# Down weights requested as soon as a batch's sums are stored, the first batch's down products in two free banks, and a wait moved into the first expert step

## The chip, the cores and the metric

The kernel runs on one core of a Trainium2 chip. The metric is the device time of one execution in microseconds (us), as the median of three runs; a profiled execution of the same program gives the trace. Five engines work side by side, each on its own list of instructions, and wait for each other through semaphores: PE (TensorE, matrix products), ACT (ScalarE), DVE (VectorE), POOL (GpSimd) and SP (SyncE, which here issues most of the transfers). PEld is PE's loading of weights.

## The reference

A decoder layer on x of 4 batches of 512 rows of 256: an exponentially decayed sequence mix, a cross attention, and a feed-forward block with one shared expert and eight routed ones, of which every row takes the best two. In short:

```python
x = x + tanh(mix(silu(ln(x) @ W_in.T + b_in)) @ W_out.T + b_out)
x = x + softmax(masked(Q K.T / 16)) @ V                # Q from ln(x), K and V from ctx
f = ln(x)
shared = (silu(f @ sg.T) * (f @ su.T)) @ sd.T
scores, idx = top_k(sigmoid(f @ router.T + bias), 2); scores /= scores.sum()
routed = sum over the two experts e of f's row: score * (silu(f @ gate[e]) * (f @ up[e])) @ down[e]
x = x + shared + routed
```

All of it is float32; 2048 rows in all, hidden width 512.

## The kernel before

The change touches the last third of the kernel, from the end of attention on.

**Shared expert.** PE does it batch by batch (`shared`, t = 0 to 3). Per batch there are four pieces i of the hidden width: `shared_up(t, i)` writes gate and up products of a piece into banks 2 and 4 (i even) or 3 and 5 (i odd), in split single precision (three products for one); ACT applies silu (`shared_silu`), DVE multiplies (`shared_hidden`). Then `shared_down(t, q)` makes the down products of the batch's four row tiles q, each in a bank of its own (`down_bank`), and DVE adds each to x in place (`shared_sum`, which counts up `s_x3`). For batch 0 all four row tiles use banks 6 and 7 alternately, so tiles 2 and 3 wait for the sums of tiles 0 and 1. For batches 1 and 2, tiles 2 and 3 use banks 0 and 1; for batch 3, banks 4 and 5.

**Routing.** While PE works on batch 0, DVE computes each row's two experts and its slot in a list sorted by expert, and then which expert each tile of 128 slots belongs to (`tile_exp`, the lines at L853 to L856). POOL then sends all rows to their slots in DRAM: 32 scatters (`indirect_dma_start` at L411) of 128 rows, first choice then second choice, in four groups of eight; each group waits for a column of weights that DVE copies (`weight_column`), and the columns of the second choice can only be copied when the scatters of the first choice have landed. Those two copies stand in DVE's list amid the work on batch 1.

**Expert weights.** Between the pieces of batches 1 to 3, ACT and DVE split each routed expert's gate and up weights into a high and a rest part (`weights_high`, `weights_rest` at L865). The down weights `ew_down` have no room of their own until late: they take the memory of `rows_all` (experts 0 to 3, free when the scatters have landed) and of `x` (experts 4 to 7: expert 4 + t lies where batch t of x was).

**SP's queue**, in order: store x's batches 0, 1, 2 into `sums` as each is complete (`begin_sums`); wait for all scatters; load the rows of the first six expert tiles; load the down weights of experts 0 to 3, then 4 to 6 (each waits until its batch of x is stored); store batch 3; load expert 7; then a row load per tile as slots come free.

**Routed experts.** 39 tiles of 128 rows. Per tile PE turns the rows (`rows_turn`), makes `gate` and `up` in split precision, turns the hidden product (`hidden_turn`) and makes `down`; `step` interleaves two tiles. Ahead of the first step PE makes tile 0's gate and up, then waits for all of x's sums and for seven experts' down weights (`s_dn`). The rows of tile 0 are turned between the ups and the downs of batch 3. Steps run in loops of six (`Fori`). POOL adds each tile's weighted result to `sums` (L420), and at the end SP copies `sums` to the output.

Of the kernel before, what the change touches and what calls it, by code (L numbers as in the profile page):

```python
# [14 lines left out]
B, S, D = 4, 512, 256  # L15
E, I = 8, 512
DC = D // P
IC = I // P
QT = S // P
# [21 lines left out]
def decoder_layer(nc, a, out):  # L41
    ctx = ExitStack()
    with ctx:
# [220 lines left out]
        @block.sync  # L264
        def _(sp):

            def context(t):
                sp.dma_start(ctxT[t], chunked(a["ctxT"][t])).then_inc(s_ctx[t], 16)

            def rows_of(t):  # L270
                sp.dma_start(x[:, t * QT:(t + 1) * QT, :], x_dram[:, t * QT:(t + 1) * QT, :]).then_inc(s_x[t], 16)

            sp.dma_start(w1["w_k"], chunked(a["wkT"])).then_inc(s_w["w_k"], 16)
            context(0)
            rows_of(0)
            sp.dma_start(w1["w_v"], chunked(a["wvT"])).then_inc(s_w["w_v"], 16)
            sp.dma_start(w1["w_in"], chunked(a["w_inT"])).then_inc(s_w["w_in"], 16)
            context(1)
            sp.dma_start(w1["w_out"], chunked(a["w_outT"])).then_inc(s_w["w_out"], 16)
            rows_of(1)  # L280
            sp.dma_start(w1["w_q"], chunked(a["wqT"])).then_inc(s_w["w_q"], 16)
            for t in range(2, B):
                context(t)
                rows_of(t)
            for i, w in enumerate(("sh_gateT", "sh_upT")):
                sp.dma_start(sh_gu[:, i, :].rearrange("p (c n) -> p c n", c=DC), chunked(a[w])).then_inc(s_shw, 16)
            sp.dma_start(sh_down[:, :, :], chunked(a["sh_downT"])).then_inc(s_shw, 16)

            sp.wait_ge(s_zero, 2)
            sp.dma_start(slot_in.rearrange("(t p) c -> p t c", p=P),  # L290
                         pad_row[:, :].unsqueeze(1).to_broadcast([P, SLOT_TILES, ROW])).then_inc(s_zeroed, 16)
            sp.dma_start(sums[B * S:, :], pad_row[:, 0:D]).then_inc(s_begun[B], 16)


            for t in range(1, B):
                sp.wait_ge(s_vp, 2 * t)
                load_gate_up(sp, t - 1)

            def stage(g):
                if g >= 2:  # L300
                    sp.wait_ge(s_fill, g - 1)
                sp.dma_start(mask_tile[:, g % 2, :], mask_dram[g * P:(g + 1) * P, :]).then_inc(s_mt[g % 2], 16)

            sp.wait_ge(s_vp, 2 * B)
            stage(0)
            stage(1)
            load_gate_up(sp, B - 1)
            for g in range(2, NT):
                stage(g)

            sp.wait_ge(s_pv, NT)
            for e in range(E // 2, E):
                load_gate_up(sp, e)

            def begin_sums(t):
                sp.wait_ge(s_x3, QT * (t + 1))
                sp.dma_start(sums[t * S:(t + 1) * S, :].rearrange("(q p) d -> p q d", p=P),
                             x[:, t * QT:(t + 1) * QT, :]).then_inc(s_begun[t], 16)

            for t in range(B - 1):  # L320
                begin_sums(t)

            def load(j, r):
                i = RING * j + r
                sp.dma_start(slot_row[r][:, :], slot_in[bass.ds(i * P, P), :]).then_inc(s_sl[r], 16)  # L325

            def load_again(j, r):
                i = RING * j + r

                sp.wait_ge(s_slT, i - RING + 1)  # L330
                sp.wait_ge(s_added, 16 * (i - RING) + 16)
                load(j, r)

            for sent in s_sent[0] + s_sent[1]:
                sp.wait_ge(sent, 16 * NT // 2)
            for r in range(RING):
                load(0, r)
            for e in range(E // 2):
                load_down(sp, e)
            for t in range(B - 1):  # L340
                sp.wait_ge(s_begun[t], 16)
                load_down(sp, E // 2 + t)
            begin_sums(B - 1)
            sp.wait_ge(s_begun[B - 1], 16)
            load_down(sp, E - 1)
            with sp.Fori(1, SLOT_TILES // RING) as j:
                for r in range(RING):
                    load_again(j, r)
            for r in range(SLOT_TILES % RING):
                load_again(SLOT_TILES // RING, r)  # L350

            sp.wait_ge(s_added, 16 * SLOT_TILES)
            sp.dma_start(out.rearrange("b s d -> (b s) d"), sums[0:B * S, :]).then_inc(s_out, 16)
            sp.wait_ge(s_out, 16)
# [250 lines left out]
        def _(dve):  # L605
# [176 lines left out]
                                        ALU.mult).then_inc(s_shid, 1)  # L782

            def shared_sum(t, q):
                down_bank = 6 + q % 2 if q < 2 or t == 0 else 2 + q if t == B - 1 else q - 2
                dve.wait_ge(s_sdn, QT * t + q + 1)
                nc.vector.tensor_tensor(x[:, t * QT + q, :], bank[down_bank][:, 0:D], x[:, t * QT + q, :],  # L787
                                        ALU.add).then_inc(s_x3, 1)
# [5 lines left out]
            def then(ins):  # L794
                steps[0] += 1
                ins.then_inc(s_route, 1)
                dve.wait_ge(s_route, steps[0])
# [52 lines left out]
            for half in range(2):  # L850
                weight_column(0, half)

            then(tt(tile_past[:, :, :], upto[0:1, :, NT].unsqueeze(1).to_broadcast([1, SLOT_TILES, E]),  # L853
                    tile_start[:, :, :], ALU.is_le))
            then(nc.vector.tensor_reduce(tile_exp_f[:, :], tile_past[:, :, :], AX.X, ALU.add))
            ts(tile_exp[:, :], tile_exp_f[:, :], float(E - 1), None, ALU.min).then_inc(s_texp, 1)  # L856

            for q in range(2):
                shared_sum(0, q)
            feat_split(1)  # L860
            for q in range(2, QT):
                shared_sum(0, q)
            def weights_rest(e):
                dve.wait_ge(s_wh, e + 1)
                nc.vector.tensor_tensor(ew_rest[:, e, :], gate_up(e), ew_high[:, e, :], ALU.subtract).then_inc(s_wr, 1)  # L865
# [58 lines left out]
        def _(pe):  # L924
# [139 lines left out]
            def shared_up(t, i, begun):  # L1064
                if begun or i >= 2:

                    pe.wait_ge(s_shid, IC * t + max(i - 1, 0))
                if i == 0:
                    pe.wait_ge(s_fr, t + 1)
                for w, k in enumerate((2, 4)):  # L1070
                    def cols_of(part, c):
                        return part[:, w, c * I + i * P:c * I + (i + 1) * P]

                    ins = sum_over(bank[k + i % 2][:, :],
                                   [p for c in range(DC) for p in (
                                       (cols_of(sh_high, c), feat_high[:, c, :]),
                                       (cols_of(sh_high, c), feat_rest[t][:, c, :]),
                                       (cols_of(sh_rest, c), feat_high[:, c, :]))])
                ins.then_inc(s_sgu, 1)

            def down_bank(t, q):

                if q < 2 or t == 0:
                    return 6 + q % 2
                return 2 + q if t == B - 1 else q - 2

            def shared_down(t, q, chunks):
                for i in chunks:  # L1090
# [4 lines left out]
            def shared(t, begun, todo):  # L1095
                for i in todo:
                    shared_up(t, i, begun)
                if t == B - 1:
                    rows_turn(0, 0, False)
                if t == 0:  # L1100
                    pe.wait_ge(s_both, 1)
                    mm(bank[0][:, 0:NT * E], before[:, :], picks, start=True, stop=True)
                    mm(bank[1][:, 0:NT * E], ones[:, 0:P], picks, start=True, stop=True).then_inc(s_rank, 1)

                pe.wait_ge(s_shid, IC * t + IC - 1)
                if begun:
                    pe.wait_ge(s_x3, QT * t)
                for q in range(2):
                    shared_down(t, q, range(IC - 1))
                pe.wait_ge(s_shid, IC * t + IC)  # L1110
                for q in range(2):
                    shared_down(t, q, range(IC - 1, IC))
                for q in range(2, QT):
                    if t == 0:
                        pe.wait_ge(s_x3, QT * t + q - 1)
                    shared_down(t, q, range(IC))


# [61 lines left out]
            up(0, e)  # L1180

            pe.wait_ge(s_x3, NT)
            pe.wait_ge(s_dn, 16 * (E - 1))

            def step(j, r, last):
                i = RING * j + r
                par = r % 2
                if last >= 1:
# [5 lines left out]
                hidden_turn(i, par)  # L1194
                if last >= 1:
                    up(1 - par, e_next)
                down(i, par, e)


            without_last = (LAST_FROM - 1) // RING  # L1200
            with pe.Fori(0, without_last) as j:
                for r in range(RING):
                    step(j, r, 2)
            pe.wait_ge(s_wr, E - 1 + IC)
# [40 lines left out]
```

## Time and profile before

| | us |
|---|---|
| median of three runs (lowest, highest) | 478.29 (477.62, 479.37) |
| the profiled execution | 477.77 |
| its span, first to last instruction | 476.0 |
| PE busy | 436.1 (92%) |
| DVE busy | 215.9 (45%) |
| ACT busy | 155.4 (33%) |
| POOL busy | 129.6 (27%) |

The span is what the trace covers; the 1.8 us between it and the execution's time lie outside the trace. All times below are us from the span's start. Busy shares are averages over stages with different limits; the granted clock of TensorE was 0.975 of full speed over the span.

### The profile page before, as it was taken

To read this page: it belongs to the slowest core of one execution; us is meant where nothing else is said; L and a number is where in the kernel's file an instruction comes from. 1 tells how busy PE (TensorE), PEld (TensorE's weight loads), DVE (VectorE), ACT (ScalarE), POOL (GpSimd) and SP (SyncE) were. 2 spreads that over 40 slices of the span, in tenths; PEclk is the share of its full clock that TensorE was granted. 3 is DMA by queue.
4 is the path that set the end of the run, shared out by engine and by line. 5 is a ranking of instruction groups with operands and counts; after the bars stand their busy time and mean duration, and the time that the engine had idled before them with its cause. 6 is when DMAs were issued, how large, how long until landed. Compare 5 with 4: busy or idle time off the path is not lost.

```text
span 476.0 us, 6469 instructions
## 1 busy us (share of the span) xinstructions
PE 436.1 (92%) x1978; PEld 337.6 (71%) x1979; DVE 215.9 (45%) x519; ACT 155.4 (33%) x294; POOL 129.6 (27%) x125
## 2 busy tenths in 40 slices
PE   4979999989999999799996999999999999999970
PEld 1564665556777777687884888888888888888850
DVE  2644656538767658474572353233323323323310
ACT  1422232456555545234250332222222223222210
POOL 2121212201101010687710142232233223223230
PEclk9997999999999999999998899999999999999995
DMA  7999022000000045324368133233332323323225
GB/s 236 395 331 280 6 83 99 11 11 13 12 17 17 2 136 217 113 78 145 127 191 286 28 57 55 44 55 50 52 55 45 55 50 49 55 45 55 26 30 187
DMA packets 37460, 45.23 MB, mean 95 GB/s; under 512 B 3360, under 2 KB 30752, under 8 KB 37408
## 3 DMA queue, kind: packets, MB, share of 16 engines
q1 hardware_dynamic: 29440, 35.34, 23.1%
q0 software_dynamic: 7152, 9.34, 11.9%
q10 hardware_dynamic: 848, 0.28, 0.3%
q8 instruction: 12, 0.20, 0.2%
q14 instruction: 8, 0.07, 0.0%
HBM read 28.24 MB, written 18.82 MB: 99 GB/s over the span
## 4 chain that ended last, share of the span: by engine, by line
PE 58%; issue 19%; POOL 9%; DVE 5%; DMA 3%; ACT 2%; SPq 2%; POOLq 1%; DVEq 0%
PE bank L929 51%; POOL slot_in L411 8%; PE bank L1163 4%; DMA ew_down<-in_down_w 2%; PE bank L1142 2%; DMA early<-in_ctxT 1%; SPq L261 1%; PE bank L936 1%; DVE st L616 1%; DVE work L664 1%; ACT L538 1%; POOL rs L380 1%; POOL x L387 1%; SPq L325 1%; DMA slot_in<-rows_all,slot 1%
## 5 line engine op out<-in xcount | busy, mean ns | idle before, releaser
L420 POOL DMA_INDIRECT sums<-work x39 | 62.0, 1589 | 163.3 <-ACT work L580 160.9
L903 DVE COPY work<-bank 128x512 f32<-128x512 f32 x39 | 27.0, 691 | 110.1 <-PE bank L1163 110.1
L929 PE MATMUL bank<-ew_high,row_high 128*128 x156 | 72.6, 466 | 4.4 <-issue 4.4
L929 PE MATMUL bank<-ew_down,work 128*128 x312 | 73.8, 379 | 0.9 <-DVE work L903 0.9
L929 PEld LDWEIGHTS bank<-ew_down,work 128*128 128x128 f32 x312 | 59.0, 189 | 10.6 <-issue 1.1
L929 PE MATMUL bank<-ew_high,row_rest 128*128 x156 | 62.3, 400 | 0.0
L929 PE MATMUL bank<-ew_rest,row_high 128*128 x156 | 62.2, 399 | 0.0
L580 ACT ACTIVATE work<-bank,work 128x256 f32<-128x256 f32 x39 | 18.5, 474 | 116.8 <-PE bank L929 116.8
L380 POOL TENSOR_TENSOR rs<-mv,minus_half 128x1 f32<-128x1 f32 (+1 forms) x24 | 16.8, 701 | 114.5 <-DVE mv L624 114.5
L411 POOL DMA_INDIRECT slot_in<-rows_all,slot x32 | 37.9, 1184 | 27.3 <-DVE rows_all L848 17.8
L929 PE MATMUL bank<-work,early 128*128 128x512 f32 x64 | 32.0, 646 | 6.1 <-DVE work L664 5.2
L929 PEld LDWEIGHTS bank<-ew_high,row_high 128*128 128x128 f32 x156 | 29.9, 192 | 9.4 <-issue 4.9
L573 ACT ACTIVATE work<-bank 128x512 f32<-128x512 f32 x39 | 23.3, 598 | 38.7 <-PE bank L929 38.7
L899 DVE TENSOR_TENSOR work<-work,bank 128x512 f32<-128x512 f32 x39 | 26.8, 687 | 19.6 <-PE bank L929 19.6
L929 PEld LDWEIGHTS bank<-ew_high,row_rest 128*128 128x128 f32 x156 | 29.7, 191 | 7.0
L929 PEld LDWEIGHTS bank<-ew_rest,row_high 128*128 128x128 f32 x156 | 30.0, 192 | 4.6
L929 PE MATMUL bank<-ew_gu,work 128*128 128x256 f32 x128 | 31.5, 389 | 0.5 <-ACT work L490 0.2
L1091 PE MATMUL bank<-sh_down,work 128*128 128x256 f32 x128 | 29.2, 383 | 2.5 <-DVE x L787 2.4
L929 PE MATMUL bank<-ew_gu,qT_featT 128*128 128x512 f32 x64 | 29.9, 593 | 0.0
L1091 PEld LDWEIGHTS bank<-sh_down,work 128*128 128x128 f32 x128 | 23.8, 190 | 7.1 <-DVE x L787 2.8
L929 PE MATMUL bank<-feat_high,sh_high 128*128 128x512 f32 x64 | 26.4, 413 | 1.2 <-DVE work L781 1.0
L929 PEld LDWEIGHTS bank<-work,early 128*128 128x128 f32 x64 | 12.8, 207 | 20.5 <-issue 17.2
(129 smaller groups left out, 645.7 us busy)
## 6 DMA issues: line engine op xcount, KB each, us to landing
slot_in<-pad_row SPq DMA_DIRECT2D x1, 5031.0 KB, 26.3
work<-slot_in SPq DMA_DIRECT2D x39, 129.0 KB, 2.1
ew_gu<-in_gate_w SPq DMA_DIRECT2D x8, 512.0 KB, 7.5
ew_gu<-in_up_w SPq DMA_DIRECT2D x8, 512.0 KB, 9.0
ew_down<-in_down_w SPq DMA_DIRECT2D x8, 512.0 KB, 7.4
x<-in_x SPq DMA_DIRECT2D x4, 512.0 KB, 8.3
sums<-x SPq DMA_DIRECT2D x4, 512.0 KB, 3.4
ctx_late<-in_ctxT SPq DMA_DIRECT2D x3, 512.0 KB, 8.7
```

Source lines behind the costliest of these rows:

```text
L261: eng.dma_start(ew_down[:, e, :].rearrange("p (c n) -> p c n", c=IC), chunked(a["down_w"][e])).then_inc(s_dn if e < E - 1 else s_dn_last, 16)
L380: nc.gpsimd.tensor_tensor(rs[:, 0:m], mv[:, :, 1], minus_half[:, 0:m], ALU.pow).then_inc(s_rs, 1)
L411: nc.gpsimd.indirect_dma_start(out=slot_in, out_offset=bass.IndirectOffsetOnAxis(ap=slot[:, k, n:n + 1], axis=0), in_=rows[:, n, :], in_of ...
L420: nc.gpsimd.indirect_dma_start(out=sums, out_offset=bass.IndirectOffsetOnAxis(ap=slot_row[r][:, D:D + 1].bitcast(I32), axis=0), in_=ex_y[: ...
L573: nc.scalar.activation(ex_act[:, par, :], bank[1 + par][:, :], ACT.Silu).then_inc(s_eact, 1)
L580: nc.scalar.activation(ex_y[:, par, :], bank[6 + par][:, 0:D], ACT.Copy, scale=slot_row[r][:, D + 1:D + 2]).then_inc(s_ey, 1)
L899: tt(ex_hid[:, par, :], ex_act[:, par, :], bank[3 + par][:, :], ALU.mult).then_inc(s_ehid, 1)
L903: nc.vector.tensor_copy(ex_hidT, bank[5][:, :].rearrange("p (a b) -> p a b", a=IC)).then_inc(s_ehTc, 1)
L929: ins = mm(dst, lhsT, rhs, start=(n == 0), stop=(n == len(pairs) - 1))
L1091: ins = mm(bank[down_bank(t, q)][:, 0:D], cols(sh_hid, i, q), sh_down[:, i, :], start=(i == 0), stop=(i == IC - 1))
L1142: ins = nc.tensor.transpose(bank[0][:, c * P:(c + 1) * P], slot_row[r][:, c * P:(c + 1) * P], ident[:, :])
L1163: ins = nc.tensor.transpose(bank[5][:, c * P:(c + 1) * P], ex_hid[:, par, c * P:(c + 1) * P], ident[:, :])
```

## The change

SP now loads the down weights of experts 4, 5 and 6 each as soon as the store of its batch of x has landed, ahead of the wait for the scatters; only the four of experts 0 to 3 follow the first row loads. The first shared batch's down products of tiles 2 and 3 go to banks 4 and 5, without waiting for the sums of tiles 0 and 1; in exchange the first two pieces of batch 1, which write banks 4 and 5, wait for the sums of tiles 2 and 3. On DVE the split of batch 1's features and batch 0's four sums come ahead of the computation of the tile experts. On PE the wait for the seven down weights moves from ahead of the first step to ahead of that step's down products, for which the first six steps are written out instead of looped.

```diff
             for t in range(B - 1):
                 begin_sums(t)
+                sp.wait_ge(s_begun[t], 16)
+                load_down(sp, E // 2 + t)
...
             for e in range(E // 2):
                 load_down(sp, e)
-            for t in range(B - 1):
-                sp.wait_ge(s_begun[t], 16)
-                load_down(sp, E // 2 + t)
...
             def shared_sum(t, q):
-                down_bank = 6 + q % 2 if q < 2 or t == 0 else 2 + q if t == B - 1 else q - 2
+                down_bank = 6 + q if q < 2 else 2 + q if t in (0, B - 1) else q - 2
...
+            feat_split(1)
+            for q in range(QT):
+                shared_sum(0, q)
             then(tt(tile_past[:, :, :], upto[0:1, :, NT].unsqueeze(1).to_broadcast([1, SLOT_TILES, E]),
                     tile_start[:, :, :], ALU.is_le))
             then(nc.vector.tensor_reduce(tile_exp_f[:, :], tile_past[:, :, :], AX.X, ALU.add))
             ts(tile_exp[:, :], tile_exp_f[:, :], float(E - 1), None, ALU.min).then_inc(s_texp, 1)
-
-            for q in range(2):
-                shared_sum(0, q)
-            feat_split(1)
-            for q in range(2, QT):
-                shared_sum(0, q)
...
+                if t == 1 and i < 2:
+
+                    pe.wait_ge(s_x3, 3 + i)
...
-                if q < 2 or t == 0:
-                    return 6 + q % 2
-                return 2 + q if t == B - 1 else q - 2
+                if q < 2:
+                    return 6 + q
+                return 2 + q if t in (0, B - 1) else q - 2
...
                 for q in range(2, QT):
-                    if t == 0:
-                        pe.wait_ge(s_x3, QT * t + q - 1)
                     shared_down(t, q, range(IC))
...
             pe.wait_ge(s_x3, NT)
-            pe.wait_ge(s_dn, 16 * (E - 1))
-
-            def step(j, r, last):
+
+            def step(j, r, last, first=False):
...
+                if first:
+                    pe.wait_ge(s_dn, 16 * (E - 1))
                 down(i, par, e)
...
-            with pe.Fori(0, without_last) as j:
+            for r in range(RING):
+                step(0, r, 2, r == 0)
+            with pe.Fori(1, without_last) as j:
```

## Rows read from the trace of the kernel before

**Rows 1.** Chain that ended last, 238 to 260: start us, us, what.

```profile
238.83 2.46 DMA slot_in<-rows_all,slot
...
258.21 1.22 issue
```

**Rows 2.** Timeline of PE, 254 to 272: start us, us, line, work, idle before.

```profile
254.59 0.40 PE L929 MATMUL bank<-ew_high,row_rest 128*128 x1
...
259.42 0.79 PE L929 MATMUL bank<-ew_high,row_high 128*128 x1 [4.44 <-issue]
...
266.76 0.58 PE L929 MATMUL bank<-ew_high,row_high 128*128 x1
...
270.39 1.89 PE L929 MATMUL bank<-ew_down,work 128*128 x8
...
271.93 0.58 PE L929 MATMUL bank<-ew_high,row_high 128*128 x1
```

**Rows 3.** Windows: us, busy us (instructions) per engine, granted clock, DMA share, GB/s.

```profile
190.00:196.00 6.00, 3.60 (x17) 2.86 (x16) 4.83 (x14) 0.00 (x0) 2.95 (x3) 1.00 0.07 25
...
244.10:258.20 14.10, 10.88 (x52) 8.91 (x50) 8.05 (x10) 3.93 (x6) 0.00 (x0) 0.97 0.98 322
...
259.40:264.00 4.60, 4.58 (x14) 3.80 (x15) 0.34 (x1) 0.87 (x2) 0.00 (x0) 0.50 0.35 114
```

**Rows 4.** Timeline of PE and its weight loads, 193 to 197.

```profile
193.20 3.32 PEld L1091 LDWEIGHTS bank<-sh_down,work 128*128 128x128 f32 x16 [2.80 <-DVE x L787]
...
196.57 0.59 PE L929 MATMUL bank<-feat_high,sh_high 128*128 128x512 f32 x1
```

**Rows 5.** Timeline of DVE, 191 to 196.

```profile
191.46 0.66 DVE L853 TENSOR_TENSOR work<-upto,tile_start 1x312 f32<-1x312 f32 x1
...
192.74 0.73 DVE L787 TENSOR_TENSOR x<-bank,x 128x256 f32<-128x256 f32 x2
...
193.41 1.20 DVE L760 TENSOR_TENSOR feat_rest<-qT_featT,feat_high 128x1024 fp32r<-128x1024 f32 x1
...
195.23 0.42 DVE L787 TENSOR_TENSOR x<-bank,x 128x256 f32<-128x256 f32 x1 [0.62 <-PE bank L1091]
```

**Rows 6.** Timeline of DVE, 207 to 242.

```profile
207.74 2.29 DVE L865 TENSOR_TENSOR ew_rest<-ew_gu,ew_high 128x2048 fp32r<-128x2048 f32 x1 [1.11 <-ACT ew_high L548]
...
217.92 0.24 DVE L848 COPY rows_all<-weight 128x8 f32<-128x8 f32 x1 [5.50 <-DMA slot_in<-rows_all,slot]
...
218.74 0.67 DVE L781 TENSOR_TENSOR work<-work,bank 128x512 f32<-128x512 f32 x1
...
220.51 2.30 DVE L865 TENSOR_TENSOR ew_rest<-ew_gu,ew_high 128x2048 fp32r<-128x2048 f32 x1 [1.10 <-ACT ew_high L548]
...
238.85 2.31 DVE L865 TENSOR_TENSOR ew_rest<-ew_gu,ew_high 128x2048 fp32r<-128x2048 f32 x1 [1.11 <-ACT ew_high L548]
```

**Rows 7.** Timeline of PE and its weight loads, 220 to 245.

```profile
220.66 0.39 PE L929 MATMUL bank<-feat_high,sh_high 128*128 128x512 f32 x1
...
223.46 0.19 PEld L929 LDWEIGHTS bank<-feat_high,sh_high 128*128 128x128 f32 x1 [0.30 <-DVE work L781]
...
244.68 0.38 PE L1142 MATMUL bank<-ident,work 128*128 128x128 f32 x2
```

**Rows 8.** Timeline of POOL, 208 to 240.

```profile
208.13 2.73 POOL L411 DMA_INDIRECT slot_in<-rows_all,slot  x1 [0.31 <-issue]
...
237.56 0.96 POOL L411 DMA_INDIRECT slot_in<-rows_all,slot  x1 [0.30 <-issue]
...
238.83 0.96 POOL L411 DMA_INDIRECT slot_in<-rows_all,slot  x1 [0.31 <-issue]
```

**Rows 9.** Timeline of SP, the third store of x.

```profile
234.09 0.36 SPq L317 DMA_DIRECT2D sums<-x  x1
```

**Rows 10.** Landings of the stores of x, all four.

```profile
DMA to landing us min/median/max: 3.0/3.4/7.1
```

**Rows 11.** Landings of the first six row loads, 240 to 246.

```profile
DMA to landing us min/median/max: 2.1/2.7/3.7
```

## The prediction

> **What bounds the kernel now.** I read the chain of waits first, from its end backwards. From about 264 us to the last tile it is nothing but PE, one expert tile per 5.17 us (266.76 to 271.93) [rows 2]. So whatever moves the first expert tile moves the end by the same amount, and the question is what sets that start. Just ahead of it the chain leaves PE: it runs from the last scatter on POOL through its landing (238.83 + 2.46 = 241.29) to SP's queue of loads, and the last needed down weights land at 258.21 [rows 1]. The timeline of PE shows the price. The last matmul of tile 0's gate and up starts at 254.59, matmuls there follow each other every 0.23 us, so the next could start at 254.82; it starts at 259.42 [rows 2]. That is 4.60 us of waiting. The windows then show a second price: from 259.4 to 264.0 the granted clock is 0.50, that is 1.2 GHz, where an earlier stretch of the same kernel has 1.00 (2.4 GHz) [rows 3]. The first step takes 259.42 to 266.76 = 7.34 us, 2.17 more than the next one [rows 2].
>
> **Part 1, down weights.** Three of seven 512 KB loads leave SP's queue behind the row loads, and PE's wait for all seven moves from ahead of step 0 to just ahead of its down products. In the next step, which is not disturbed, the down products begin 270.39 - 266.76 = 3.63 us after the gate [rows 2]. Started at 254.82, step 0 asks for the weights at 258.45. Even the unchanged loads landed at 258.21, so the moved wait alone would about do. With four loads left: between 244.10 and 258.20 the core moved 322 GB/s x 14.1 us = 4.54 MB [rows 3], of which three loads are 1.57 MB; my estimate for the last landing is 258.2 - 1.57 / 0.322 = 253.3, five us of slack. The 4.60 us go, and since the clock was still granted at 0.97 over the 14 us that end inside that wait [rows 3], the 2.17 go with them: **6.77 us**. x's sums for the last batch, the other wait at that place, are not in the chain.
>
> What the moved loads cost: each is now issued after a store of x has landed, 3.0 to 3.4 us after its issue (7.1 behind full queues) [rows 10]. Queued behind them on SP are the later stores and then the wait for the scatters. The third store was issued at 234.09 [rows 9]; 3.4 later is 237.5, before the scatters' 241.29 [rows 1]: hidden, with 3.8 us of cover. POOL's adds, which wait for all stores, come after tile 0's down products. Six steps are written out instead of looped. The shared batches are straight-line code too and their matmuls keep 0.23 us apart, so I put this at 0; the other end is the 1.22 us of issue at the start of the steps [rows 1], which already lies in the 4.60.
>
> **Part 2, banks.** PE's weight loads for the first batch's products 2 and 3 wait 2.80 us for sums 0 and 1 to free banks 6 and 7 [rows 4]. In banks 4 and 5 they need not. They would start at 190.40, and the next batch's first up at 190.40 + (196.57 - 193.20) = 193.77. Its new wait is for sum 2. DVE now does the split (1.20), sums 0 and 1 (0.73) and sum 2 (0.42) from 191.46 on [rows 5]: 193.8. The wait is worth under 0.1 us, and the gain there 2.7 us.
>
> **How much of it reaches the end** is decided downstream, by POOL. DVE holds a copy that must wait for the sixteenth scatter; it runs at 217.92 after 5.50 us of waiting, and behind it sit sums 2 and 3 of batch 1 and the hidden products of batch 2 [rows 6]. The first of these ended at 218.74 + 0.67 = 219.41. PE's third up of batch 2 needs it; before it came at 220.66, unheld [rows 7]; 2.7 earlier would be 217.96, so it is held to 219.45 and keeps 1.2. Behind that hidden product DVE's next split waited 1.10 for ScalarE [rows 6]; ScalarE will be early, so the second hidden product, for which PE's weight load at 223.46 waited [rows 7], comes 1.1 earlier. PE keeps **1.1 us** out of 2.7.
>
> POOL itself is not advanced. At the head of the scatters the split (1.20) and the tile-expert comparison (0.66) change places [rows 5]: bounds -1.2 and +0.5 us, value 0.
>
> But the 1.1 us meet the last scatter. Row by row, a scatter takes 0.96 us, except where it begins while DVE subtracts two SBUF tiles: the one at 208.13 began inside the subtraction of 207.74 to 210.03 and took 2.73, ending 0.83 after it [rows 6, 8]. The last scatter began at 238.83, 0.02 us ahead of the subtraction of 238.85 to 241.16, and escaped with 0.96 [rows 6, 8]. With PE and so DVE 1.1 earlier that subtraction runs from 237.75 to 240.05, and a scatter beginning at 238.83 ends at 240.88 instead of 239.79: 1.1 later. The scatter before it, at 237.56, has only 0.19 us to spare; if it is caught, both slip and the last ends at 240.88 + 0.30 + 0.96 = 242.14, 2.35 later.
>
> The rows of the first tile are loaded after the last landing, and the first load lands 2.1 us after its issue [rows 11]: 241.29 + 2.1 = 243.4 before, 244.5 or 245.7 after. PE turns them at 244.68 before [rows 7], and would be ready at 243.6. So it turns them at 244.5 (0.2 gained) or 245.7 (1.0 lost). Six in ten for the first: **0.3 us lost**. The whole of part 2 thus comes back, as a wait of 0.9 to 2.1 us ahead of the turn.
>
> The Trainium skill bears on this ("SBUF — State Buffer", Who interferes with whom): it says that a VectorE operation with two SBUF inputs blocks a GpSimd one that reads SBUF, but that a probe saw tensor_tensor not stall a DMA, as descriptor generation needs the write side. By the rows above (2.73 against 0.96) the scatter is held, so the trace goes with the first half; by the second half the 1.1 us would be kept whole.
>
> **Part 3, tile experts.** Their three operations move behind sum 3 of batch 0, about 195 us; PE first asks for them after 250. Cost 0. On DVE they now stand where it had idle time (0.62 ahead of the sum at 195.23 [rows 5]).
>
> **Sum** against the profiled run of 477.77 (span 476.0): 477.77 - 6.77 + 0.3 = 471.3. That run lies 0.5 below the median of 478.29; I split that and say **471.6**. What tells a change from none here is about 0.5%, 2.4 us: 475.9 to 480.7.
>
> **Rivals.**
> A. The scatters are not held by the earlier subtraction. Then PE keeps 1.1 us: 477.77 - 6.77 - 1.1 = **469.9**, or 469 if the scatters also begin earlier. Against it stands the 2.73; for it, that its place is a matter of 0.2 us. The second half of the Trainium skill's rule above ("SBUF — State Buffer") would come out here.
> B. The scatters slip by 2.35 and PE's wait ahead of the turn, then 2.1 us, drops the clock. A wait of 2.80 on the loading side left 1.00 in its window [rows 3, 4], against it; the long one cost 2.17. 471.0 + 1.0 + 2.2 = **474.2**.
> C. The wait for the down weights still ends last: it decides if the last of the four lands after 258.45, and takes all back at about 263. Early loads share the transfer engines with the scatters and the row loads; but that needs them five us later than seven loads were. 476 to 478, **477**.
> D. Slower: SP's order. The wait for the third store now stands ahead of the row loads. If the store lands after 241.3 the first tile is late by the difference; gain is gone from 6.8 us on, a landing at 248, 13.9 us after issue where the longest seen is 7.1 [rows 9, 10]. Past 250.5 it is slower by over 0.5%: **482** for a store of 18 us. The Trainium skill ("DMA: Bandwidth & Descriptors", Issuing engines are not separate DMA queues) says that transfers of all issuers run on the same 16 engines and interleave, which is how a scatter and a store could slow each other.
>
> **How the numbers follow.** Forecast 0.58, with 470.7 to 472.4 of its own (scatters slipping by 1.1 to 2.4, and the 0.5 between run and median); A 0.17, B 0.13, C 0.08, D 0.04. The range from 469.8 to 473.6 holds the forecast, most of A and a share of B, and leaves out B's worse half, C, D and A's far end, under 2 in 10. Faster by over 0.5%: the forecast, A, B and a quarter of C: 0.90. Within: 0.07. Slower: most of D, 0.03.
>
> **What would show it.** Right: no PE gap between up and gate at the first tile, granted clock 1.00 through the first step, a step of 5.2 us; three of SP's down loads before 241 us; no gap in PE at 190 us; DVE's copy still at about 218; the subtraction at 237.7 and one of the last two scatters over 2 us; a PE wait of 0.9 to 2.1 us ahead of the first turn. Wrong: a gap ahead of the first down products (C), the turn at 243.6 without a wait (A), clock 0.50 after the turn (B), row loads issued late after a landed scatter (D).

## The result and the profile after

| | before | after |
|---|---|---|
| median of four runs (lowest, highest), us | 477.96 (476.29, 479.37) | 470.38 (470.13, 470.76) |
| profiled execution, span, us | 476.0 | 468.4 |

The ratio of the times is 0.9843, 95% interval 0.981 to 0.9877: faster by 1.2 to 1.9%. The forecast was 471.6, with 469.8 to 473.6 as its range.

The page of the changed kernel, its span and the granted clock in 40 slices of the span (each digit in tenths of full speed, 9 is 90% or more):

```profile
span 468.4 us, 6437 instructions
...
PEclk9998999999999999999999999999999999999995
```

The timeline of PE around the first expert step (start, length, work, idle before):

```profile
243.82 0.44 PE L1138 MATMUL bank<-ident,work 128*128 128x128 f32 x2 [0.96 <-DMA work<-slot_in]
...
253.79 0.40 PE L925 MATMUL bank<-ew_high,row_rest 128*128 x1
254.02 0.40 PE L925 MATMUL bank<-ew_high,row_high 128*128 x1
...
257.47 1.89 PE L925 MATMUL bank<-ew_down,work 128*128 x8
259.01 0.58 PE L925 MATMUL bank<-ew_high,row_high 128*128 x1
...
262.63 1.89 PE L925 MATMUL bank<-ew_down,work 128*128 x8
```

The gap of 4.44 us [rows 2] is gone: the last matmul of tile 0's up (253.79) and the first of the next gate (254.02) stand 0.23 us apart. The first step takes 254.02 to 259.01 = 4.99 us where it took 7.34. The window over it has the full clock, where before it was 0.50 [rows 3]:

```profile
252.00:264.00 12.00, 12.00 (x61) 10.07 (x60) 5.07 (x9) 3.34 (x7) 1.93 (x1) 1.00 0.37 112
```

SP's timeline, and the landings (least, median, greatest, from the issue) of the four down loads that are left behind the row loads:

```profile
197.13 0.37 SPq L261 DMA_DIRECT2D ew_down<-in_down_w  x1
...
220.94 0.37 SPq L261 DMA_DIRECT2D ew_down<-in_down_w  x1
232.10 0.37 SPq L317 DMA_DIRECT2D sums<-x  x1
235.01 0.37 SPq L261 DMA_DIRECT2D ew_down<-in_down_w  x1
241.77 2.71 SPq L327 DMA_DIRECT2D work<-slot_in  x6
244.53 2.41 SPq L261 DMA_DIRECT2D ew_down<-in_down_w  x4
```

```profile
DMA to landing us min/median/max: 4.6/5.9/7.2
```

Three down loads stand at 197, 221 and 235 us, ahead of the scatters' landing. The last of the other four is issued at 246.1 and lands no later than 246.1 + 7.2 = 253.3. The down products ask at 257.47, so at least 4.2 us of slack lie behind it.

What came back is seen on POOL, on DVE and in the chain of waits:

```profile
191.61 1.31 POOL L410 DMA_INDIRECT slot_in<-rows_all,slot  x1 [17.87 <-DVE rows_all L847]
...
236.84 0.96 POOL L410 DMA_INDIRECT slot_in<-rows_all,slot  x1 [0.30 <-issue]
238.10 1.89 POOL L410 DMA_INDIRECT slot_in<-rows_all,slot  x1 [0.30 <-issue]
```

```profile
204.76 0.18 DVE L847 COPY rows_all<-weight 128x8 f32<-128x8 f32 x1 [3.21 <-DMA slot_in<-rows_all,slot]
...
217.09 0.18 DVE L847 COPY rows_all<-weight 128x8 f32<-128x8 f32 x1 [6.96 <-DMA slot_in<-rows_all,slot]
...
236.85 2.31 DVE L861 TENSOR_TENSOR ew_rest<-ew_gu,ew_high 128x2048 fp32r<-128x2048 f32 x1 [1.11 <-ACT ew_high L547]
```

```profile
238.10 3.59 DMA slot_in<-rows_all,slot
...
241.77 2.00 DMA work<-slot_in
243.82 0.44 PE bank L1138 x2
```

The last scatter began at 238.10, inside DVE's subtraction of 236.85 to 239.16, and took 1.89 us instead of 0.96 [rows 8]; from its start to its landing 3.59 instead of 2.46 us [rows 1]. PE stood 0.96 us ahead of the first turn (243.82), as the chain says, for the rows that are loaded behind that landing.

**A measure free of the head.** The first 190 us are the same program, but not the same time: two profiles of kernels that differ only later had these windows (granted clock in the third column from the right), and their first scatters began at 188.88 and 193.14:

```profile
0.00:40.00 40.00, 28.75 (x98) 17.88 (x100) 20.32 (x63) 10.13 (x15) 8.25 (x26) 1.00 0.99 312
40.00:95.00 55.00, 50.85 (x193) 32.25 (x192) 29.53 (x80) 19.12 (x30) 12.66 (x11) 1.00 0.24 85
```

```profile
0.00:40.00 40.00, 28.72 (x92) 17.74 (x94) 19.24 (x57) 9.24 (x13) 8.26 (x26) 0.96 1.00 310
40.00:95.00 55.00, 52.65 (x188) 32.64 (x187) 28.32 (x79) 18.47 (x29) 12.55 (x11) 0.97 0.24 84
```

So I compare, beside the times, the *distance* from the first scatter's start to the start of the second tile's down products; behind those every kernel runs 205.3 to 205.8 us to its end. Before it is 270.39 - 192.44 = 77.95, after 262.63 - 191.61 = 71.02. Two profiles of one kernel differ in it by 0.19 and 0.29 us (after and run 5, runs 4 and 11); runs 1 and 12, also one kernel, differ by 1.43, for a reason that run 12 shows. The span's 7.6 us are thus 6.93 of the change and 0.83 of an earlier head, less 0.16 further on.

### The profile page after: what moved, and what is told of

Read it like the earlier page. It is cut to its first block, busy times and chain, and to the rows that moved or that the text cites. A ratio compares the mean times of both kernels' runs of the same rounds, so it can differ in the third digit from the quotient of the medians.

```text
span 468.4 us, 6437 instructions
## 1 busy us (share of the span) xinstructions
PE 433.3 (93%) x1978; PEld 335.4 (72%) x1979; DVE 215.8 (46%) x519; ACT 155.5 (33%) x294; POOL 130.6 (28%) x125
## 4 chain that ended last, share of the span: by engine, by line
PE 60%; issue 19%; POOL 9%; DVE 5%; DMA 2%; ACT 2%; POOLq 1%; SPq 0%; DVEq 0%
PE bank L925 52%; POOL slot_in L410 8%; PE bank L1159 4%; PE bank L1138 2%; PE bank L1089 1%; DMA early<-in_ctxT 1%; PE bank L932 1%; DMA slot_in<-rows_all,slot 1%; DVE st L615 1%; DVE work L663 1%; ACT L537 1%; POOL rs L379 1%; POOL x L386 1%; DVE work L780 0%; DMA work<-slot_in 0%
## 5 line engine op out<-in xcount | busy, mean ns | idle before, releaser
L410 POOL DMA_INDIRECT slot_in<-rows_all,slot x32 | 38.9, 1217 | 27.3 <-DVE rows_all L847 17.9
L925 PE MATMUL bank<-work,early 128*128 128x512 f32 x64 | 30.5, 622 | 6.1 <-DVE work L663 5.2
```

Source lines behind the costliest of these rows:

```text
L410: nc.gpsimd.indirect_dma_start(out=slot_in, out_offset=bass.IndirectOffsetOnAxis(ap=slot[:, k, n:n + 1], axis=0), in_=rows[:, n, :], in_of ...
L925: ins = mm(dst, lhsT, rhs, start=(n == 0), stop=(n == len(pairs) - 1))
```

## The experiments

The groups 1 to 4, 5 to 8 and 9 to 12 each ran on one chip, beside runs of the kernel before there, and the ratio is to those; over all of them the kernel before went from 472.9 to 479.4 us. Distances come from one profile each.

| run | median us | ratio to before (95%) | distance us |
|---|---|---|---|
| before | 477.96 | | 77.95 |
| after | 470.38 | 0.9843 (0.981 to 0.9877) | 71.02 |
| 1 wait only | 471.17 | 0.9896 (0.9866 to 0.9927) | 71.01 |
| 2 loads only | 471.14 | 0.9885 (0.9845 to 0.9925) | 73.13 |
| 3 banks only | 478.27 | 1.0031 (1.0006 to 1.0056) | 78.30 |
| 4 without banks | 470.57 | 0.9865 (0.983 to 0.99) | 72.37 |
| 5 after again | 470.18 | 0.9866 (0.9816 to 0.9915) | 70.83 |
| 6 late turn | 469.20 | 0.9852 (0.98 to 0.9904) | 69.58 |
| 7 late columns | 472.40 | 0.9913 (0.9883 to 0.9944) | 71.86 |
| 8 both | 469.13 | 0.984 (0.9789 to 0.9891) | 70.74 |
| 9 subtraction later | 468.16 | 0.98 (0.9757 to 0.9844) | 69.52 |
| 10 both, loads in another order | 468.09 | 0.9816 (0.9784 to 0.9847) | 68.52 |
| 11 without banks, again | 471.54 (one run) | | 72.66 |
| 12 wait only, again | 472.81 (one run) | | 72.44 |

**1. Wait only.** On the kernel before, with the first six steps written out as in the change:

```diff
-            pe.wait_ge(s_dn, 16 * (E - 1))
...
+                if first:
+                    pe.wait_ge(s_dn, 16 * (E - 1))
                 down(i, par, e)
...
-            with pe.Fori(0, without_last) as j:
+            for r in range(RING):
+                step(0, r, 2, r == 0)
+            with pe.Fori(1, without_last) as j:
```

> The kernel before, with only the wait for the seven down weights moved from ahead of step 0 to ahead of its down products (first six steps written out); all seven loads still follow the row loads. My theory (the wait stood 3.6 us too early, and the half clock was its echo): the seventh load lands at about 258.2, the down products ask at 258.4, so nearly the whole 6.8 us come: 471 to 471.6 against 478, no PE gap ahead of the gate, granted clock 1.00 in step 0, a gap ahead of the first down products of at most 0.5 us. Rival (the loads had to be early): the wait only changes place, PE stops about 4 us ahead of the down products, clock falls, 475 to 478.

PE at the first down products of this run:

```profile
258.23 0.40 PE L929 MATMUL bank<-ew_high,row_rest 128*128 x1
258.46 1.89 PE L929 MATMUL bank<-ew_down,work 128*128 x8
```

No idle time stands ahead of them, and all of the 6.9 us are there, with seven loads still behind the row loads. The rival falls. The margin is small: the seventh load was issued at 249.3 and landed within 8.4 us, by 257.7, so 0.8 us of slack are sure, where the whole change has 4.2.

**2. Loads only.** The other half of the same edit, the wait left where it was:

```diff
                 begin_sums(t)
+                sp.wait_ge(s_begun[t], 16)
+                load_down(sp, E // 2 + t)
...
-            for t in range(B - 1):
-                sp.wait_ge(s_begun[t], 16)
-                load_down(sp, E // 2 + t)
```

> The kernel before, with only the loads of experts 4, 5 and 6 issued as soon as their batch of x is stored; PE's wait for the seven stays ahead of step 0. My theory: four loads behind the row loads land at about 253.3, PE is there at 254.8, so this alone also gives the 6.8 us: 471 to 471.6, no PE gap. Rival (the wait's place is what counts): the four still land after 254.8, a gap of 1 to 4 us stays and the clock may fall: 473 to 477.

The gate of the first step in this run:

```profile
256.05 0.50 PE L928 MATMUL bank<-ew_high,row_high 128*128 x1 [0.17 <-issue]
```

0.17 us are left of 4.44, and that is issue, with no transfer named. So either half alone ends the stall; together they are one gain, not two. The distance is still 2.1 us longer than in run 1; runs 4, 11 and 12 show where most of it comes from.

**3. Banks only.** On the kernel before, the banks of batch 0, the two new waits and DVE's order, as in the change. One of its places:

```diff
-                if q < 2 or t == 0:
-                    return 6 + q % 2
-                return 2 + q if t == B - 1 else q - 2
+                if q < 2:
+                    return 6 + q
+                return 2 + q if t in (0, B - 1) else q - 2
```

> The kernel before, with only the banks of batch 0, the two new waits of batch 1 and DVE's order (split and sums ahead of the tile experts). My theory: PE keeps about 1 us up to the first turn, but the last scatter is caught by a subtraction and lands 0.4 to 1.1 us later, and the loads behind it with it: 478 to 479, no gain. Rival (the 2.7 us of PE reach the end): 475.3.

Its last scatter, and PE's gap ahead of the first step:

```profile
237.83 1.89 POOL L411 DMA_INDIRECT slot_in<-rows_all,slot  x1 [0.30 <-issue]
```

```profile
259.65 0.79 PE L926 MATMUL bank<-ew_high,row_high 128*128 x1 [5.89 <-issue]
```

As expected: the scatter is caught by the subtraction, PE reaches its wait earlier and stands there longer (5.89 us against 4.44). 0.3% slower by the times; the distance is 0.35 longer, little more than two profiles of one kernel differ by. The half clock behind the stall is shorter here: the first step takes 259.65 to 266.45 = 6.80 us, not 7.34.

**4 and 11. Without banks.** The changed kernel with the bank part and DVE's order taken back (the edit of run 3 the other way round), run twice.

> The changed kernel without the bank part and DVE's order (loads and wait moved only). My theory: the bank part is worth nothing, so this equals the changed kernel within 0.5 us: 470.2 to 471.2, with no PE wait ahead of the first turn and the last scatter at 0.96 us. Rival (the bank part gives about 1 us or more): 471.5 to 473.

> The changed kernel without the bank part, once more, for the clock behind PE's 2.40 us wait ahead of batch 0's third product. If the fall of the clock there is a matter of chance, the 16 matmuls behind the wait take either 3.7 us or 5.1 to 5.4; if it follows from the kernel, again 5.1. In the first case at 3.7, the distance from the first scatter to the second tile's down products is that of the changed kernel, 71.0.

PE's 16 matmuls behind the wait that the bank part removes: the kernel before first, then run 4 with the clock in the window behind it, then run 11:

```profile
193.20 3.72 PE L1091 MATMUL bank<-sh_down,work 128*128 128x256 f32 x16 [2.40 <-DVE x L787]
```

```profile
194.09 5.12 PE L1090 MATMUL bank<-sh_down,work 128*128 128x256 f32 x16 [2.40 <-DVE x L786]
```

```profile
194.00:197.00 3.00, 2.91 (x7) 2.35 (x8) 1.50 (x3) 0.00 (x0) 2.39 (x3) 0.50 0.15 55
```

```profile
192.35 5.41 PE L1090 MATMUL bank<-sh_down,work 128*128 128x256 f32 x16 [2.40 <-DVE x L786]
```

The wait is the same 2.40 us each time. In the profile of the kernel before the 16 matmuls took 3.72 us; here 5.12 and 5.41. In run 4 the granted clock is 0.50 from their start; in run 11 it is 1.00 for their first microsecond and 0.50 two microseconds in. The distance is 72.37 and 72.66, 1.35 to 1.83 us over the changed kernel's 71.02 and 70.83. Neither theory nor rival of run 4 fits both measures: by the medians (470.57 against 470.38) the two can't be told apart, by the distance the bank part gives something in these executions, and by another way than the one I costed.

**12. Wait only, again.** The kernel of run 1 once more.

> The kernel before with only the wait moved, once more, for the same question: 3.72 us behind the 2.4 us wait in the first run. By chance either; by the kernel again 3.7, and 71.0 us from the first scatter to the second tile's down products.

```profile
193.83 5.19 PE L1091 MATMUL bank<-sh_down,work 128*128 128x256 f32 x16 [2.40 <-DVE x L787]
```

5.19 us, where run 1 had 3.72 behind a wait of 2.41: 1.47 more, and the distance is 1.43 longer. Same kernel, the same wait, and either clock: of the six profiles that have this wait (before, 1, 2, 4, 11, 12) the clock fell in four (2, 4, 11, 12) and held in two. In the eight profiles of kernels without the wait the batch's 32 matmuls ran in one row, in 7.32 to 7.34 us, no slower than 3.72 for 16. The fall explains 1.69 of the 2.12 us by which run 2's distance is longer than run 1's (5.41 us there). Some 0.4 are left; run 2 keeps the loop and the wait ahead of the gate, run 1 neither, and which of the two costs it was not tried.

What decides the clock was not tried either. The six profiles go in pairs by the start of the first scatter, which tells how late in the execution the wait stands: 191.59 and 191.65 us (5.41 both), 192.44 and 192.63 (3.72 both), 193.07 and 193.34 (5.19 and 5.12). So the time at which the wait falls may decide; six profiles don't settle it. The Trainium skill ("TensorE: Matmul & The Clock Gate", Part 1) says that what sets the clock watches the engine on a rhythm of its own that no kernel starts, so that the moment of a change varies; two outcomes of one kernel agree with that, and no run here shows it directly.

**5. After again.** Unchanged, as a yardstick.

> The changed kernel once more, for comparison on the same chip. As before: 6 to 8 us under the kernel before; the last scatter held to about 1.9 us by a subtraction, and a PE wait of about 1 us ahead of the first turn.

The last scatter took 1.92 us and PE waited 0.94 ahead of the turn.

**6. Late turn.**

```diff
-                if t == B - 1:
-                    rows_turn(0, 0, False)
...
                 for q in range(2):
                     shared_down(t, q, range(IC - 1, IC))
+                if t == B - 1:
+                    rows_turn(0, 0, False)
```

> The changed kernel, with the turn of tile 0's rows moved from ahead of batch 3's down products to behind the first two of them, 3.6 us later on PE. My theory (the bank part's gain comes back as the wait for the late last scatter): the wait of about 1 us disappears and the end comes 0.9 to 1.0 us earlier than the changed kernel in the same stretch. Rival (PE is held elsewhere, by DVE's products or by row_rest): no change in the distance from the first scatter to the first down products.

PE has no idle time ahead of the turn, and the distance is 69.58, 1.25 to 1.44 shorter. That is the wait of about 0.95 and 0.26 to 0.46 more, by which DVE's second copy ran earlier in this profile (25.02 us behind the first scatter, against 25.48 and 25.28).

**7. Late columns.** DVE's two copies of weight columns moved to where their scatters have landed:

```diff
-                    if t == 1 and i == 1:
+                    if t == 1 and i == 3:
                         weight_column(1, 0)
+                    if t == 2 and i == 1:
+                        weight_column(1, 1)
...
-                    if t == 1 and q == 1:
-                        weight_column(1, 1)
```

> The changed kernel, with DVE's two copies of the second choice's weight columns moved behind later products (the first behind the fourth hidden product of batch 1, the second behind the second of batch 2), where their scatters have landed. My theory: DVE stalls no more, PE keeps the 2.7 us of the bank part through batches 1 to 3, but meets the row loads behind the last scatter: PE waits 2 to 3 us ahead of the first turn and the end is within 0.5 us of the changed kernel. Rival (DVE's stall was what cost the gain): 1 to 1.6 us faster.

Its last scatter and the first turn:

```profile
241.59 0.96 POOL L410 DMA_INDIRECT slot_in<-rows_all,slot  x1 [0.30 <-issue]
```

```profile
246.17 0.44 PE L1138 MATMUL bank<-ident,work 128*128 128x128 f32 x2 [3.28 <-DMA work<-slot_in]
```

DVE's copies wait no more and PE meets the row loads, 3.28 us early. But the distance grew by 0.84 to 1.03, which I had not expected: with DVE no longer standing still, its subtractions fall elsewhere on the scatters. Of the last sixteen, four are held as before, but for longer: 3.07, 2.72, 1.43 and 1.89 us, where in the changed kernel it is 2.10, 2.83, 1.44 and 1.89. From the sixteenth to the start of the last scatter it is 25.53 us instead of 23.71 (48.45 - 22.92 against 46.49 - 22.78, from the first one's start); the last itself is not held now, and ends 49.41 us behind the first one's start instead of 48.38.

**8. Both** edits, 6 and 7.

> The changed kernel with both edits (late turn, late weight columns). My theory: PE keeps the 2.7 us of the bank part, asks for tile 0's rows 3.6 us later and waits for them 0 to 0.5 us: 2.0 to 2.7 us faster than the changed kernel, measured from the first scatter to the first down products; the four down loads still land before these. Rival (a further bound behind these two, the down loads or DVE): 1 us or less.

```profile
258.27 1.99 PE L925 MATMUL bank<-ew_down,work 128*128 x8 [1.87 <-DMA ew_down<-in_down_w]
```

The turn does not wait, but the first down products do, 1.87 us, for the last down load. The rival holds here: there was a further bound, the loads. The late scatters are only a part of it. That load was issued at 248.15 and took 10.00 us to land, where the changed kernel's four took at most 7.2 and run 7's, behind scatters as late, at most 8.7. After 7.2 us it would have landed at 255.35, ahead of PE's ask at 258.27 - 1.87 = 256.40. Why it was slow in this profile stays open.

**9. Subtraction later.** On the changed kernel, one subtraction of DVE moved behind one more product, past the last scatter:

```diff
-                    if i in (0, 2):
+                    if i in (((0, 2),) * 3 + ((1, 2),))[t]:
                         weights_rest(2 * t - 2 + i // 2)
```

> The changed kernel, with DVE's subtraction for expert 4 moved one piece later in batch 3 (behind the second hidden product, some 3 us), so that it starts after the last scatter. My theory (a scatter that starts inside a subtraction of two SBUF tiles waits for its end): the last scatter takes 0.96 us instead of 1.89 and lands 0.9 us earlier, the PE wait ahead of the first turn falls from 0.95 to under 0.1, and from the first scatter to the second tile's down products it is 70.1 us instead of 70.8 to 71.0. Rival (the last scatter is late for another reason, the transfer of the third early load): its landing and PE's wait stay.

Its last scatter, and the turn:

```profile
238.85 0.96 POOL L410 DMA_INDIRECT slot_in<-rows_all,slot  x1 [0.30 <-issue]
```

```profile
243.46 0.44 PE L1138 MATMUL bank<-ident,work 128*128 128x128 f32 x2
```

0.96 us, and no wait ahead of the turn. The early load's transfer is still issued 3.11 us ahead of the last scatter (3.09 in the changed kernel), so it was not what held the scatter; the subtraction was. The distance fell to 69.52, by 1.31 to 1.50 and so more than the wait of about 0.95: DVE's second copy, which stands ahead of the edit, ran 0.25 to 0.45 earlier in this profile (25.03 us behind the first scatter), as in run 6.

**10. Both, loads in another order.** Run 8's kernel, and on SP the four down loads behind three row loads:

```diff
-            for r in range(RING):
+            for r in range(RING // 2):
                 load(0, r)
             for e in range(E // 2):
                 load_down(sp, e)
+            for r in range(RING // 2, RING):
+                load(0, r)
```

> The changed kernel with late turn and late weight columns, and with the four remaining down loads issued behind the first three row loads instead of all six. My theory (in the run with both edits the down loads behind the late scatters had become the bound, 1.87 us): they land 1.5 to 2.5 us earlier, PE's wait ahead of the first down products falls under 0.5 us, and from the first scatter to the second tile's down products it is 68.8 to 69.4 us, against 70.8 to 71.0 for the changed kernel and 69.6 with the late turn alone. Rival (transfers share one rate, order gains nothing): 70.5.

```profile
254.56 0.40 PE L927 MATMUL bank<-ew_high,row_rest 128*128 x1
254.80 1.89 PE L927 MATMUL bank<-ew_down,work 128*128 x8
```

No wait ahead of the down products, 68.52 us, the shortest of all: 2.3 to 2.5 under the changed kernel. The last of the four loads was issued at 244.0 and landed within 7.2 us, by 251.2. How much of the gain over run 8 is the order is not shown: the load that took 10.00 us there took at most 7.2 here, and the last scatter ended 48.13 us behind the first one's start instead of 49.40, which an order behind the scatters can't bring about. By their medians this and run 9 are the fastest versions (468.09 and 468.16); the intervals of their ratios overlap the changed kernel's, so it is the distance, of one profile each, that separates them.

## Why the prediction was right, and where it was not

**The stall.** 4.60 us were costed; the gate stands 66.98 us behind the first scatter before and 62.41 after, 4.57. Right, and runs 1 and 2 show that each half of the edit does it alone, as the sum for the moved wait (asked at 258.45, landed at 258.21) had said of the first.

**The half clock behind it.** 2.17 costed, 7.34 - 4.99 = 2.35 measured. Right.

**The loads' landing** was estimated at 253.3, and came by 253.3. In run 8 they bound all the same, where PE was ready 2.3 us earlier (65.47 - 1.87 = 63.60 us behind the first scatter, after 65.86), the last scatter ended 1.0 later and the last load took 10.0 us instead of at most 7.2.

**The bank part.** It came back by the links that were named: DVE's copy ran 25.48 us behind the first scatter before and after (217.92 - 192.44, 217.09 - 191.61), the subtraction came 1.2 earlier (45.24 us behind it, before 46.41), caught the last scatter by 0.93 us, and PE waited 0.96 (0.9 was said). The size was off by little: 0.3 us lost was said, as the mean of 0.2 gained and 1.0 lost; the first case came, with 0.03 gained (turn 52.24 and 52.21 us behind the first scatter). It was a near thing: the last scatter but one began at 236.84, 0.01 us ahead of the subtraction, and escaped; in runs 3, 5 and 6, with the same order, it escaped by 0.02 to 0.05. Run 9 shows the link by itself. The Trainium skill ("SBUF — State Buffer", Who interferes with whom) says that a VectorE operation with two SBUF inputs contends with a GpSimd one that reads SBUF, and that the second to issue waits for the first: 1.89 us with the subtraction and 0.96 without agree. In the other order it does not come out here: the subtraction of 236.85 began inside a scatter and took 2.31 us, where those that began outside one took 2.28 to 2.37. That tensor_tensor does not stall a DMA issued there, which the section reports of a probe, did not hold for these scatters; the measurement decides.

**The step that failed** is the value of the wait that the bank part removes. I took from one profile that a PE wait of that length leaves the clock at 1.00, in the sum of part 2 and against rival B, and so valued the removal at what PE gains in start times alone. In four of six profiles the clock fell behind it, for 1.4 to 1.7 us of slower matmuls. Against the changed kernel without its bank part that is a gain, in those executions. The forecast did not suffer: in the kernel before, PE had 4.60 us to wait for the down weights, and a lateness of 1.7 us would vanish in them.

**Not named:** DVE's other copy. With PE 2.7 us earlier it waited too (204.76, 3.21 us), and PE stood 0.92 us ahead of batch 1's down products. I see no cost of it, since the second copy, which sets the time behind it, ran 25.48 us behind the first scatter before and after.

**The rest of the 7.6 us.** 0.83 us of the profile's gain is the head of the run, not the change. For the profiled run 471.3 was forecast and 470.14 measured. Of these 1.16 us, 0.83 is the head, 0.33 the bank part, about 0.1 the stall and the half clock, less 0.16 further on. The head was not forecast and could as well have gone the other way, so the near hit is in part luck.

## What to carry to other kernels

A wait belongs directly ahead of the first instruction that needs it: here that alone ended a stall of 4.6 us and the half clock behind it, with 0.8 us to spare. When an engine is made earlier, follow what its partners will then overlap: here DVE's subtraction slid onto POOL's last scatter and the gain came back as a wait. Measure between two events around the change when the rest of the kernel moves more from run to run than the change does.

## What the runs showed of the hardware

The same 2.4 us wait of PE was followed by a granted clock of 1.00 in two profiles and 0.50 in four, in one case with the same kernel both ways (3.72 and 5.19 us for 16 matmuls). In the two the first scatter began at 192.4 to 192.7 us, in the four earlier or later; that this decides is not shown.

Over all fourteen profiles, 99 scatters began while DVE subtracted two SBUF tiles. 97 of them ended 0.82 to 0.87 us after the subtraction's end, however early in it they began (1.42 to 3.07 us long); the two that escaped began within 0.05 us of its start. The 335 others behind the first of each run took 0.96 to 0.99. In turn, 62 subtractions that began while a scatter ran took 2.28 to 2.31 us, no longer than the rest.

And the head of the run, with no edit in it, moved the first scatter from 188.88 to 193.34 us; in the earliest the granted clock was 1.00 throughout, in the others 0.93 to 1.00 by stretch.
